# First projections of a decoder layer: one written-out pass with the weights turned between products

### What does this kernel compute?

```python
n  = layernorm(x)
q  = (n @ a_q_w.T + a_q_b) / sqrt(32)      # first projections
k  =  n @ a_k_w.T + a_k_b
v  =  n @ a_v_w.T + a_v_b
x1 = x + softmax(q @ k.T) @ v @ a_out_w.T + a_out_b   # interleaved pass, per head
k2, v2 = split(ctx @ c_Wkv + c_bkv)                   # interleaved pass
q2 = layernorm(x1) @ c_Wq + c_bq                      # interleaved pass
x2 = x1 + cross_attention(q2, k2, v2)
out = x2 + mixture_of_experts(layernorm(x2))
```

### What was edited?

`linear_phase` and its loops over chunks are replaced by `opening_phase`, which is written out chunk by chunk. x is loaded ahead of the weights. Only the query weight is turned before the first product; the key weight, the value weight and the output weight are turned in between products. Turned blocks go through three PSUM banks (two before), products through five (four before). The split queries and keys leave through rings of three tiles, the values through two, where there were two whole chunks of each. The pass also loads and splits the weights of the interleaved pass, scales its biases and loads its first context rows, into buffers that both passes share. The interleaved pass loses this work; it begins with the turning of the context and its first product, and the first scores come after them.

```diff
-def linear_phase(nc, sems, tag, *, src, rows, tiles, chunks, ident, weights, stats_ln,
...
+def opening_phase(nc, sems, *, x, ctx, weights, biases, q, k, v, middle, ident):
...
+    TT = 4
+    N = TT * QR
+    CHUNKS = TOK // N
+    TB, OB = 3, 5
+    RAW, RING, VR = 3, 3, 2
...
+    names = ["wq", "wk", "wv"]
+    raw_at = {"wq": 0, "wk": 1, "wv": 2, "wo": 0, "m_wk": 1, "m_wv": 2, "m_wq": 0}
...
+                def load_w_behind(n, old):
+                    sp.wait_ge(t_split, turn_at[old, KT - 1] + 1)
+                    sp.sem_inc(turn, 1)
+                    load_w(n)
+                def store_t(n, ch, m):
+                    i = ring_of(n, ch, m) % RING
+                    sp.wait_ge(o_free, prod_at[n, ch, m] + 1)
+                    sp.sem_inc(turn, 1)
+                    for part, tile in enumerate((t_hi, t_lo)):
+                        sp.dma_start((q if n == "wq" else k)[m, part, :, N * ch:N * ch + N], as_f32(tile[:, i, :])).then_inc(t_stored[i], DMA)
...
+                sp.dma_start(xh[:, 0, :, :], x[0:N, :].rearrange(rows_p, p=QR)).then_inc(x_first_loaded, DMA)
+                load_w("wq")
+                for j, n in enumerate(("wq", "wk", "m_wk", "m_wq")):
+                    sp.dma_start(b_raw[:, j, :], biases[n].rearrange("(m p) -> p m", p=P),
+                                 allow_slow_non_contiguous=True).then_inc(bias_loaded, DMA)
+                load_w("wk")
+                load_w("wv")
+                sp.dma_start(v_bias[:, :], biases["wv"].partition_broadcast(P)).then_inc(bias_loaded, DMA)
+                load_w_behind("wo", "wq")
+                for ch in range(CHUNKS):
+                    for m in range(KT):
+                        store_t("wq", ch, m)
+                    if ch == 0:
+                        load_w_behind("m_wk", "wk")
+                    if ch == 1:
+                        load_w_behind("m_wq", "wo")
+                    for m in range(KT):
+                        store_t("wk", ch, m)
+                    if ch == 0:
+                        load_w_behind("m_wv", "wv")
+                    for t in range(TT):
+                        store_v(ch, t)
...
+                pool.wait_ge(w_loaded["wk"], DMA)
+                pool.sem_inc(turn, 1)
+                for ch in range(1, CHUNKS):
+                    if ch >= 2:
+                        pool.wait_ge(t_ready, turn_at["h", ch - 2, KT - 1] + 1)
+                        pool.sem_inc(turn, 1)
+                    pool.dma_start(xh[:, ch % 2, :, :], x[N * ch:N * ch + N, :].rearrange(rows_p, p=QR)).then_inc(x_loaded[ch % 2], DMA)
+                whole = ctx[0:4 * CR, :].rearrange(rows_p, p=CR)
+                for a, z in row_parts(CR):
+                    pool.dma_start(c_in[a:z, :, :], whole[a:z, :, :]).then_inc(ctx_loaded, DMA)
+                pool.wait_ge(ctx_loaded, len(row_parts(CR)) * DMA)
...
+                def project(n, ch, m):
+                    bank = bank_for_products(n, ch, m)
+                    if m == 0 and n == "wq":
+                        pe.wait_ge(t_split, turn_at["h", ch, KT - 1] + 1)
+                    if m == 0 and ch == 0 and n != "wq":
+                        pe.wait_ge(t_split, turn_at[n, KT - 1] + 1)
...
+                for kk in range(KT):
+                    turn_w("wq", kk)
+                for kk in range(KT):
+                    turn_h(0, kk)
+                for ch in range(CHUNKS):
+                    for m in range(KT):
+                        project("wq", ch, m)
+                        if ch < 2:
+                            turn_w(("wk", "wo")[ch], m)
+                    for m in range(KT):
+                        project("wk", ch, m)
+                        if ch == 0:
+                            turn_w("wv", m)
+                    for t in range(TT):
+                        project("wv", ch, t)
+                        if ch + 1 < CHUNKS:
+                            turn_h(ch + 1, t)
...
+                def block_hi(n, ch, m):
+                    u, at = prod_at[n, ch, m], ring_of(n, ch, m)
+                    if at >= RING:
+                        act.wait_ge(t_stored[at % RING], at // RING * 2 * DMA)
+                    act.wait_ge(o_ready, u + 1)
+                    act.activation(t_hi[:, at % RING, :], o_bank[u % OB][:, 0:N], ACT.Identity, bias=b_col[:, names.index(n), m:m + 1]).then_inc(ohi_ready, 1)
...
+                act.wait_ge(bias_loaded, 5 * DMA)
+                for ch in range(CHUNKS):
+                    for m in range(KT):
+                        block_hi("wq", ch, m)
+                        if ch < 2:
+                            weight_hi(("wk", "wo")[ch], m)
+                    if ch + 1 < CHUNKS:
                         root(ch + 1)
...
+                moments(0)
+                hidden(0)
+                for kk in range(KT):
+                    weight_lo("wq", kk)
+                for kk in range(KT):
+                    hidden_lo(0, kk)
...
@@ -988,13 +867,14 @@
                                              start=False, stop=(t == NK - 1), skip_group_check=True)
                     last.then_inc(pv_done, 1)
 
+                for kk in range(KT):
+                    turn_ctx(0, kk)
+                project_ctx(0)
                 for hh in range(4):
                     first_scores(0, hh)
-                for kk in range(KT):
-                    turn_ctx(0, kk)
                 for s in range(STEPS):
                     for hh in range(4):
-                        if hh < PER_STEP:
+                        if hh < PER_STEP and s + hh:
                             project_ctx(PER_STEP * s + hh)
                         if hh == 0:
                             turn_max(s)
@@ -747,27 +662,14 @@
                             sp.dma_start(q2[m, part, :, S * b:S * b + S], as_f32(tile[:, m, :])).then_inc(q_stored[m], DMA)
 
                 load_qk(0)
-                load_w("wk", 0)
-                for j, n in enumerate(("wk", "wq")):
-                    sp.dma_start(b_raw[:, j, :], biases[n].rearrange("(m p) -> p m", p=P),
-                                 allow_slow_non_contiguous=True).then_inc(bias_loaded, DMA)
                 load_qk(1)
                 load_v(0)
-                load_w("wv", 1)
                 sp.dma_start(v_bias[:, :], biases["wv"].partition_broadcast(P)).then_inc(bias_loaded, DMA)
                 sp.dma_start(out_bias[:, :], biases["wo"].partition_broadcast(P)).then_inc(bias_loaded, DMA)
                 load_v(1)
                 for s in range(STEPS):
                     if s + 2 < STEPS:
                         load_qk(s + 2)
-                    if s == 0:
-                        sp.wait_ge(w_ready["wk"], KT)
-                        sp.sem_inc(turn, 1)
-                        load_w("wo", 0)
-                    if s == 2:
-                        sp.wait_ge(w_ready["wv"], KT)
-                        sp.sem_inc(turn, 1)
-                        load_w("wq", 1)
                     store_unit(PER_STEP * s)
                     if s + 2 < STEPS:
                         load_v(s + 2)
```

More of the change, by code:

```diff
@@ L97 @@
 HC = HID // HCH
-def linear_phase(nc, sems, tag, *, src, rows, tiles, chunks, ident, weights, stats_ln,
[L101 to L118, removed]
-    with Core(nc, sems) as c:
[L120 to L208, removed]
-        with nc.Block() as block:
@@ L211, in _ @@
             @block.gpsimd
             def _(pool):
[L213 to L241, removed]
-                                         allow_slow_non_contiguous=True).then_inc(bias_loaded, DMA)
[L243 to L255, removed]
-                    if out_proj:
-                        sp.wait_ge(x_done, (ch + 1) * tiles + AHEAD)
-                        sp.sem_inc(load_turn, 1)
-                        sp.dma_start(rows_of(out_proj[4], ch), x_new[:, j, :, :]).then_inc(x_stored[j], DMA)
-                    if router:
-                        sp.wait_ge(h_ready, (ch + 1) * tiles + AHEAD)
-                        sp.sem_inc(load_turn, 1)
-                        sp.dma_start(rows_of(router[3], ch), h[:, :, :]).then_inc(h_stored, DMA)
-                def step(ch, i, j, more):
-                    if more:
-                        store_rows(ch + 1, 1 - j)
-                    k = n_first if more else 0
-                    for q, (_, _, _, dram) in enumerate(transposed):
-                        for m in range(KT):
-                            k += 1
-                            sp.wait_ge(out_free, unit(ch, k) + OUT)
-                            sp.sem_inc(load_turn, 1)
-                            for part, tile in enumerate((t_hi, t_lo)):
-                                sp.dma_start(dram[m, part, :, bass.ds(ch * N, N)], as_f32(tile[:, j, q, m, :])).then_inc(stored[j], DMA)
-                    for out, dram in ((v_out and v_sb, v_out and v_out[2]), (router and score, router and router[2])):
-                        if out:
-                            k += tiles
```

(210 more changed lines are left out.)

338 lines of the change are left out of this document (118 added, 220 removed).

### What did one profiled run look like?

How to read it: one execution, slowest core, us unless ns; L and a number is a source line. 1 busy time by engine, 2 the same in 40 slices (tenths; PEclk the granted TensorE clock), 3 DMA queues, 4 the chain that set the end, 5 groups by cost and what they waited for, 6 DMA issues and landing times. The chain is left out here.

```text
span 1979.9 us, 35759 instructions
## 1 busy us (share of the span) xinstructions
PE 1781.4 (90%) x11824; PEld 1427.4 (72%) x11824; DVE 1092.9 (55%) x1861; ACT 763.9 (39%) x1377; POOL 588.7 (30%) x614
## 2 busy tenths in 40 slices
PE   4995899999999985999999999748999999999997
PEld 3884678777777764777777777537877877887776
DVE  4441565555555535777777767474555545445553
ACT  2210543333343325555455445322433424224442
POOL 0000211111111116444444444351344334115441
PEclk9998899999999996999899899859999999999999
DMA  4435766655566528876667663153763736356753
GB/s 128 174 113 173 212 170 188 172 167 166 165 176 172 159 79 190 163 152 144 143 144 157 127 146 85 44 189 97 232 216 106 229 111 207 111 157 188 266 172 85
DMA packets 210146, 310.70 MB, mean 157 GB/s; under 512 B 20224, under 2 KB 149696, under 8 KB 205424
## 3 DMA queue, kind: packets, MB, share of 16 engines
q1 hardware_dynamic: 185424, 221.11, 41.1%
q0 software_dynamic: 14528, 42.18, 9.6%
q10 hardware_dynamic: 10080, 45.88, 6.2%
HBM read 225.57 MB, written 83.53 MB: 156 GB/s over the span
## 5 line engine op out<-in xcount | busy, mean ns | idle before, releaser
L1809 DVE TENSOR_REDUCE a_part_max<-a_s_bank 112x1 f32<-112x500 f32 (+1 forms) x384 | 238.7, 673 | 91.0 <-PE a_s_bank L1572 65.7
L1712 ACT ACTIVATE a_prob<-a_st_bank 125x448 f32<-125x448 f32 x384 | 194.7, 544 | 122.8 <-PE a_st_bank L1590 84.8
L2410 DVE TENSOR_TENSOR e_u_sb<-e_u_bank,e_b_row 128x512 f32<-128x512 f32 x138 | 94.9, 688 | 244.1 <-PE e_u_bank L2165 244.1
L2163 PE MATMUL e_u_bank<-e_w_hi,e_xT_hi 128*128 128x512 f32 x552 | 221.7, 402 | 2.6 <-DVE e_xT_lo L2398 2.1
L2165 PE MATMUL e_u_bank<-e_w_hi,e_xT_lo 128*128 128x512 f32 x552 | 217.6, 394 | 0.0
L2164 PE MATMUL e_u_bank<-e_w_lo,e_xT_hi 128*128 128x512 f32 x552 | 216.6, 392 | 0.0
L1472 POOL TENSOR_TENSOR a_part_sum<-a_prob 125x448 f32<-125x448 f32 x128 | 147.4, 1153 | 187.5 <-ACT a_prob L1712 187.5
L1572 PE MATMUL a_s_bank<-a_k_st,a_q_st 104*112 104x500 f32 (+1 forms) x512 | 161.2, 359 | 26.6 <-DMA a_k_st<-k 14.1
L1590 PEld LDWEIGHTS a_st_bank<-a_q_st,a_k_st 104*125 104x125 f32 x768 | 148.5, 201 | 47.1 <-ACT a_prob L1712 17.5
L2233 ACT ACTIVATE e_g_hi<-e_g_bank 128x256 fp32r<-128x256 f32 x137 | 52.6, 384 | 332.1 <-PE e_g_bank L2172 322.1
L1590 PE MATMUL a_st_bank<-a_q_st,a_k_st 104*125 104x224 f32 x768 | 157.7, 290 | 16.5 <-ACT a_prob L1712 14.5
(11 more groups left out here) (304 smaller groups left out, 4146.9 us busy)
## 6 DMA issues: line engine op xcount, KB each, us to landing
e_w_raw<-L_ffn_Wl SPq DMA_DIRECT2D x96, 512.0 KB, 9.4
a_k_st<-k SPq DMA_DIRECT2D x96, 375.0 KB, 5.7
e_b_row<-L_ffn_bl ACTq DMA_DIRECT2D x35, 1024.0 KB, 6.0
k<-m_kt_hi SPq DMA_DIRECT2D x48, 250.0 KB, 3.0
k<-m_kt_lo SPq DMA_DIRECT2D x48, 250.0 KB, 3.6
m_q_st<-q SPq DMA_DIRECT2D x96, 112.0 KB, 3.0
m_k_st<-k SPq DMA_DIRECT2D x96, 112.0 KB, 3.0
m_c_in<-ctx POOLq DMA_DIRECT2D x12, 896.0 KB, 6.5
```

Source lines behind the costliest of these rows:

```text
L1712: act.activation(prob[:, s % 2, hh, 2 * u:2 * u + 2, :], st_bank[n % SB][0:CR, 0:2 * S].rearrange("p (e q) -> p e q", e=2), ACT.Exp).then_ ...
L1809: dve.tensor_reduce(out, scores, AX.X, ALU.max).then_inc(s_free, 1)
L2163: pe.matmul(out, xT_hi[:, slot, k, :], w_h, start=(k == 0), stop=False)
```

### How long did it take before?

| | |
|---|---|
| time, median of 3 runs | 1978.64 us (1976.83 to 1980.92) |
| profiled execution, its own time | 1981.53 us |
| its span in the trace | 1979.9 us |
| PE busy | 1781.4 us (90%) |
| VectorE (DVE) busy | 1092.9 us (55%) |
| ScalarE (ACT) busy | 763.9 us (39%) |
| GpSimd (POOL) busy | 588.7 us (30%) |
| mean granted TensorE clock | 0.951 |

### What was expected?

The matmul engine was taken to set the pace inside the first projections, with savings before the first product and at the seam. Terms of 12 + 12 + 3 = 27 us gave 1951 us, range 1938 to 1963.

### Did it help?

| | before | after |
|---|---|---|
| median, four runs each | 1979.78 us (1976.83 to 1981.93) | 1947.64 us (1944.65 to 1950.09) |
| span of the profiled execution | 1979.9 us | 1947.5 us |
| mean granted TensorE clock | 0.951 | 0.956 |

What follows compares the result with a forecast made beforehand.

Steps and rivals of the forecast that it cites:

- The start: Ahead of the first pass's first product: that product comes near 22 us instead of 42.13, 20 us earlier.
- The estimate for the loads: First pass: x lands near 7 us, the query weight near 12 us, and its turning ends near 16 us.
- Turning and splitting x: Last work before the first product: it took 6 us before, so that product comes near 22 us.
- What the start gives back: Between first-pass products: 32 transposes cost 3.7 us, the output weight 1.9 us, two waits 1.5 us each; about 12 us kept.
- The seam: Between first and interleaved pass, where PE idled 19.16 us: the maxima come some 12 us earlier relative to it.
- the smaller last store: The last store becomes smaller, which returns 1 us.
- the output weight's turning: In the second pass: this work is gone from there, which returns 2 us.
- The feared side: Stores queue behind weight loads; each of 32 blocks waits 1.1 us for its tile: 1987 us; chance of slower 0.03.

### Why was the prediction right, and by how much its terms were off?

The main cause of the measured 32 us (ratio 0.9838) is that TensorE waits less at two places. At the start, the first product comes at 19.02 us instead of 42.13, of which the stretch of products gives back 8.0 us. At the seam to the interleaved pass, the turn of the maxima follows the last value rows after 18.9 us instead of 36.3. Both parts were run: the new first pass with the old second pass took 1960.24 us against 1978.05 (ratio 0.9911), 18 us, and the remaining 14 us, by difference, come with the prepared second pass.

- **The start.** Forecast: first product near 22 us, 20 us earlier. It was 19.02 us, 23.1 us earlier. The estimate for the loads held (statistics from 7.95 us, query weight turned from 10.89 us). Turning and splitting x took 4.2 us where 6 were forecast: x was turned right behind the weight, from 14.87 us, and the first product followed 1.29 us behind the last of its transposes, as soon as the last split was done.
- **What the start gives back.** Forecast: 8.6 us for the turned weight blocks and two waits, leaving about 12 us. Given back: 8.0 us, leaving 15.1 us (last value rows at 160.58 us, 175.66 before). The turning of 48 tiles measured 5.5 us (0.46 us for each of twelve blocks), the two waits 1.67 and 1.76 us, where 5.6 us and twice 1.5 us were forecast. The waits are the latency of ScalarE and VectorE behind the last turned block. That the sum still came out below the forecast is luck: the first block of products ran 1.65 us faster than before, where TensorE had stood idle for 6.99 us shortly ahead of it, and the forecast had not counted that. Some 0.8 us of the loss remain; there each later chunk's first product waits 1.38 us for the last split of x, where before a wait of 1.21 us stood inside the turning of x.
- **Which part of the start did it.** The forecast named x loaded first and two weights turned later, without pricing them apart. With all three weights turned ahead of x, and everything else as changed, the first product came at 31.60 us and the kernel took 1953.46 us. So late turning moves the first product by 12.6 us, of which 6.4 remain at the end of the pass. The other 10.5 us come from what stayed as changed: the order of the loads, the third bank for turned blocks, and ScalarE's table load, which no longer stands between the statistics and x's turning. These three were not run apart.
- **The seam.** Forecast: the maxima 12 us earlier relative to the seam, and 1 us for the smaller last store. Measured: 17.4 us together. This is the term that was most undersized. Of it, 2.5 us are the shorter way from the last value rows to the first load (4.19 us instead of 6.66), 12.4 us are the wait for q and k (PE's first work 0.04 us after the first issue instead of 12.46 us), and 2.5 us the rest of the chain, from PE's first work to the maxima (14.7 us instead of 17.2). The forecast shows no working for its 12 us; they equal that wait alone, with the rest of the chain left at its old length. But the context was turned and its product begun in 5.8 us instead of 7.2, with no weight to split on VectorE in between, and the product took 4.2 us instead of 5.2, since the granted clock rose to 0.97 from 173.2 us on, where before it stayed at 0.50 until 213 us.
- **Order and data both.** With scores first again and the data prepared, the kernel took 1951.90 us; with the new order but the context rows loaded late, 1952.68 us; the changed kernel took 1947.64 us. Each alone leaves TensorE standing, 11.49 us for k in one case and 13.44 us for the context rows in the other, where the changed kernel stands 4.34 us. The intervals of these ratios just touch that of the changed kernel, so it is the traces that show the loss. About 8 of the second pass's 14 us stay in either case, which points to the weights and biases prepared ahead, common to both; they were not run alone.
- **What the sum left out.** VectorE's new wait of 3.61 us for the last bias row, with a product at half pace behind it, took back 4.2 us of the lead; the output weight's turning, forecast at 2 us, gave 3.8 us, since TensorE had also waited 1.3 us between its four blocks. That the two nearly cancel is luck. With 15.1 us from the start and 17.4 at the seam they add up to the 32 us, where the forecast's terms gave 27. The bias wait isn't a gain left lying: with the bias rows loaded earlier the next step waited 3.13 us for k and the time stayed (ratio 0.9839).
- **The feared side.** Three tiles for the split queries and keys were to hold the blocks up if stores queued behind weight loads. ScalarE waited for them twice in the whole pass, 2.5 and 2.0 us, and TensorE, with five banks ahead, didn't stop for it.

### What carries over to other kernels?

At the start of a pass, load and work on what the first product needs, and put the other weights between products. What they cost there, 0.46 us for a turned block and one latency of the splitting engines at the first use, is less than they cost in front, but here it was half of the gain. At a seam between two passes, let the first work be work whose data is already in SBUF, and let loads run beneath it; order without data, and data without order, each left the matmul engine idle. A wait that the trace names at such a place need not be worth its length: look at which load would come late in its place.

### What did the runs show of the hardware that was not expected?

The first products differ in pace. In the changed kernel they follow each other every 0.20 us from the first on. Before, the first nine are 0.37 us apart:

```profile
42.67 0.57 PE L321 MATMUL p_o_bank<-p_hT_lo,p_wq_hi 128*128 128x448 f32 x1
43.05 0.57 PE L322 MATMUL p_o_bank<-p_hT_hi,p_wq_lo 128*128 128x448 f32 x1
...
46.12 0.37 PE L322 MATMUL p_o_bank<-p_hT_hi,p_wq_lo 128*128 128x448 f32 x1
46.32 0.37 PE L320 MATMUL p_o_bank<-p_hT_hi,p_wq_hi 128*128 128x448 f32 x1
```

TensorE had stood idle 6.99 us shortly before in the one, and in the other had turned blocks since 10.89 us with a pause of at most 1.29 us. The granted clock is recorded as 1.00 for both stretches, so here the pace tells what the record doesn't; this is worth 1.65 us in the first block (2.54 us instead of 4.19). The run with all three weights turned in front repeats it, and there the record shows it. TensorE stood idle 5.40 us ahead of x's turning, the products up to 34.76 us are 0.37 us apart, and the granted clock is 0.50 (the columns are explained below):

```profile
31.60:34.60 3.00, 3.00 (x8) 2.70 (x9) 0.00 (x0) 0.00 (x0) 0.10 (x1) 0.50 0.72 193
```

At the seam the record shows it too. Busy time by stretch of the changed kernel (columns: stretch, its length, busy us and instructions of PE, PEld, DVE, ACT and POOL, granted clock, DMA share, GB/s):

```profile
160.48:164.81 4.33, 0.00 (x0) 0.03 (x1) 0.69 (x1) 0.00 (x0) 0.00 (x0) 0.83 0.17 53
164.81:173.20 8.39, 6.44 (x22) 5.09 (x23) 2.72 (x4) 5.70 (x14) 2.67 (x7) 0.50 0.92 199
173.20:179.80 6.60, 3.64 (x19) 2.58 (x17) 2.50 (x4) 1.86 (x5) 0.00 (x0) 0.97 1.07 243
179.80:183.00 3.20, 0.95 (x5) 0.50 (x3) 0.06 (x1) 2.73 (x3) 0.00 (x0) 0.60 1.14 239
183.00:187.00 4.00, 2.73 (x8) 2.31 (x9) 1.84 (x3) 0.00 (x0) 2.35 (x1) 0.50 0.85 228
187.00:195.00 8.00, 8.00 (x42) 6.79 (x41) 2.54 (x4) 2.66 (x5) 0.00 (x0) 0.98 0.25 94
```

An idle seam of 4.33 us is still followed by 8 us at 0.50, which is 1.2 GHz of 2.4. From 173.20 us the clock is up, but TensorE is busy for only 3.64 of the next 6.60 us, and the clock falls a second time (0.60 in the stretch behind, then 0.50). Before, behind 19.16 us of idle time, 18 us ran at 0.50:

```profile
194.80:213.00 18.20, 12.55 (x40) 9.42 (x40) 7.44 (x12) 10.11 (x24) 1.28 (x2) 0.50 1.11 283
```

The Trainium skill, in "TensorE: Matmul & The Clock Gate", section "What's actually happening", says: "the default state is throttled, and activity releases the throttle." These stretches agree with it: the seam without the wait for q and k did not spare the slow stretch. It let useful work run through it, and the stretch lasted 8.4 us instead of 18.2 us, with the second one behind it.
